# Two transformer blocks on one core: the causal cut of self attention's transposed probabilities by GpSimd's index select instead of mask matmuls

## The chip, the cores and the metric

One core of a Trainium2 chip runs one program. The metric is device time in microseconds (us); lower is better. Times of the kernel before: 393.66, 394.11 and 394.67 us, median 394.11 us.

## The reference, cut to what matters

Two layers work on `x` of (2, 512, 128): a cross attention to a context of 154 tokens, a block with causal self attention and a mixture of four experts, a second cross attention, and a mixture of eight experts. The change touches only self attention, with 16 heads of 8 features:

```python
q = _rms(heads(wq), qn_w)
k = _rms(heads(wk), kn_w)
v = heads(wv)
scores = jnp.einsum('bhqd,bhkd->bhqk', q, k) * HD ** (-0.5)
causal = jnp.tril(jnp.ones((T, T), bool))
scores = jnp.where(causal[None, None], scores, -jnp.inf)
attn = jax.nn.softmax(scores, axis=-1)
ao = jnp.einsum('bhqk,bhkd->bhqd', attn, v).transpose(0, 2, 1, 3).reshape(B, T, C) @ wo.T
```

## The kernel before, in words

**Items and slots.** Each of the three attentions is cut into 8 items: a batch of 512 tokens and four heads. Self attention's items are numbered 8 to 15. An item is spread over slots of a fixed schedule, one head to a slot: `S_IN`, `T_IN`, `MAX_IN`, `V_IN` and `OUT_IN` (lines 168 to 172) say which item's part stands in a slot, and each engine's `attention_slot` issues its share. The order on each engine is this program order, and semaphores join the engines. In slot terms, self attention's item N has four T slots from `T_SLOT[N]`; its scores come six slots ahead (`LEAD`), its product with the values in the four slots behind, and its output a slot later. Items follow each other every four slots, so a slot of the steady part holds a head's S part of one item, a head's T part of an earlier one, and one tile of values of a still earlier one.

**S part.** `s_job` (line 959) forms a 128-row tile of scores, query by key, in order of widths 128, 512, 384, 256 (line 985), and adds the causal mask to its diagonal block with a matmul of the identity by `causal_b` (line 989). VectorE reduces each tile to its row maxima (line 1359); three PSUM banks turn. After four heads the maxima are split in three bf16 parts, transposed by TensorE (`maxima`, line 995), copied by ScalarE (line 745), and a DMA from ScalarE's queue puts them as rows into the stack `QA` (line 748).

**T part.** `t_job` (line 997) forms the scores again, transposed: key block j on the partitions, queries from 128j on, widths 512, 384, 256, 128 (line 1011). The rows of maxima in `QA` subtract the maximum in the same matmul, so its first one waits for that DMA. A second matmul adds the transposed mask to the diagonal block (line 1012). ScalarE takes the exponential into `PR` (line 735), which is double-buffered by item. The T banks are two, so the matmul of tile j waits for the exponential of tile j-2 (line 1009).

**Values.** `pass_v(N, tile)` (line 1026) multiplies key block `tile` of `PR` by the values, four heads side by side in one PSUM bank (line 1047, eight matmul records). Tile 0 waits for all of the item's exponentials (line 1030) and for the copy of the item before out of the bank, ScalarE's `O` copy (line 721, line 1032). In TensorE's slot the values stand behind the second of four S/T steps (line 1072). `heads_to_rows` (line 1058) transposes the copied item at the end of a slot.

**Side work.** Other stages run in the same slots: the projections of batch 1 before and beside item 8's T part (`prep_self(1)`), and the output projection, normalisation and gate of batch 0 beside the T parts of items 13 and 14 (`ffn0_in(0)`, lines 712, 946, 956). A slot without S work keeps its T and value parts; the last item's values stand in slots without S and T work, between the first hidden matmuls of the experts (line 1175).

**GpSimd's queue** (line 575 on) holds, in order: fills at the start; a third of the DMAs that stack batch 0's queries and keys (`self_stacks(0)`, line 417); `rows_of_self(0)` (line 624); four small copies; `self_stacks(1)`, six DMAs; `rows_of_self(1)`; two adds into `X` (line 644), needed by the experts' outputs (line 1559); and DMAs for the second cross attention. SP's queue issues the other two thirds of the stacking DMAs.

Of the kernel before, what the change touches and what calls it, by code (L numbers as in the profile page):

```python
# [39 lines left out]
ALU = mybir.AluOpType  # L40
# [3 lines left out]
P = 128  # L44
# [152 lines left out]
def build(nc, early, late, consts, vecs, bs1, ws2, b2, bs2, bv, rscale, pad_mask, sub_mask, x, out):  # L197
    with ExitStack() as ctx:
# [135 lines left out]
        s_mm, s_max = sem("s_mm"), sem("s_max")  # L334
        nparts_ready, nrows_mm, nrows_ready = sem("nparts_ready"), sem("nrows_mm"), sem("nrows_ready")
        max_rows = sems("max_rows", 2)
        t_mm, probs = sem("t_mm"), sem("probs")
        pv_mm, o_ready = sem("pv_mm"), sem("o_ready")
        oT_mm, ao_ready = sem("oT_mm"), sem("ao_ready")
        aoT_mm, aoT_ready, wo_mm, wo_used = sem("aoT_mm"), sem("aoT_ready"), sem("wo_mm"), sem("wo_used")  # L340
# [20 lines left out]
        def t_jobs(layer, hh):  # L361

            if layer == SELF:
                return [(j, P, P * j, sum(S - P * i for i in range(j))) for j in range(TB)]
            return [(0, P, 0, 0), (1, P, 0, S)] if hh == 3 else [(0, P, 0, 0)]

        REST_AT = S

        S_PER = [4 * len(s_jobs(l)) for l in range(3)]
        T_PER = [sum(len(t_jobs(l, hh)) for hh in range(4)) for l in range(3)]  # L370
# [203 lines left out]
        @block.gpsimd  # L574
        def _(pool):
            fills = [0]

            def fill(view, value, last=True):
                ins = nc.gpsimd.memset(view, value)
                if last:  # L580
                    fills[0] += 1
                    ins.then_inc(pool_fills, 1)

            def zero_rows(stack):

                fill(stack.bitcast(F32), 0.0)

            zero_rows(KS[:, K0_AT:K0_AT + K0_N])
            zero_rows(QA[:, 0:H * S])

            pool.wait_ge(rows_ready[T_CROSS0], 1)
            zero_rows(QA[:, H * S:])
            pool.wait_ge(pool_fills, fills[0])
            fill(VR[:, :, :, :], 0.0)
            pool.wait_ge(pool_fills, fills[0])
            for i in range(4):
                fill(VR[KR * i:KR * i + KR, :, :, KR * i + HD], 1.0)
                pool.wait_ge(pool_fills, fills[0])
            fill(V0[:, :, :, HD], 1.0, last=False)
            fill(V1[:, :, :, HD], 1.0)  # L600
            pool.wait_ge(pool_fills, fills[0])
            zero_rows(K1f[:, :])
            pool.wait_ge(pool_fills, fills[0])
            zero_rows(KS[:, 0:K0_AT])
            zero_rows(KS[:, K0_AT + K0_N:])
            pool.wait_ge(pool_fills, fills[0])
            fill(w_tail[:, :], 0.0)
            pool.wait_ge(pool_fills, fills[0])
            fill(tail[64:P, :], 0.0)
            pool.wait_ge(pool_fills, fills[0])  # L610
            fill(VS[:, :, :, HD], 1.0)
            pool.wait_ge(pool_fills, fills[0])
            fill(tail[96:97, :], 1.0)

            def self_stacks(b):
                for k in (SP_SELF + 2 * b, SP_SELF + 2 * b + 1):
                    stack_dmas(pool, k, range(3), POOL_COPIES)

            def rows_of_self(b):

                pool.wait_ge(rstd_ready[N_SELF], b + 1)
                ts = tiles(b)
                for by, op in ((mv[:, ts, 0:1], ALU.subtract), (sm[:, RSTD, ts].unsqueeze(2), ALU.mult)):
                    nc.gpsimd.tensor_tensor(Y[:, ts, :], (X if op == ALU.subtract else Y)[:, ts, :],
                                            by.to_broadcast([P, TB, D]), op).then_inc(y_normed, 1)
                    normed[0] += 1
                    pool.wait_ge(y_normed, normed[0])

            normed = [0]
            pool.wait_ge(pool_fills, fills[0])  # L630
            self_stacks(0)
            rows_of_self(0)
            pool.wait_ge(ctx_v, 1)
            pool.wait_ge(pv_mm, ITEMS)
            for i in range(4):
                rows = slice(KR * i, KR * i + KR)
                nc.gpsimd.tensor_copy(VR[rows, :, :, KR * i:KR * i + HD], V1R[rows, :, :, :]).then_inc(rest1_ready, 1)
            pool.wait_ge(rest1_ready, 4)
            self_stacks(1)
            rows_of_self(1)  # L640
            for b in range(B):

                pool.wait_ge(wo_used, b + 1)
                nc.gpsimd.tensor_tensor(X[:, tiles(b), :], X[:, tiles(b), :], Y[:, tiles(b), :], ALU.add)\
                    .then_inc(base_ready, 1)
            for b in range(B):
                stack_dmas(pool, SP_Q1 + b, range(3), POOL_COPIES)
# [285 lines left out]
        def _(pe):  # L933
# [63 lines left out]
            def t_job(N, hh, k):  # L997
                layer, b, g = place(N)
                h = 4 * g + hh
                if hh == k == 0:  # L1000
                    pe.wait_ge(max_rows[N % 2], 16 * (N // 2 + 1))
                    if N == 0:
                        pe.wait_ge(stack_fill, 16 * 4)
                        pe.wait_ge(maskt_ready, B)
                j, rows, q0, _ = t_jobs(layer, hh)[k]
                tj = t_index(N, hh, k)
                bk = T_BANKS[tj % 2]
                if tj >= 2:
                    pe.wait_ge(probs, tj - 1)
                if layer == SELF:  # L1010
                    mm(bank(bk, P, S - q0, q0), KSv[:, b, h, P * j:P * j + P], QAv[:, b, h, q0:S], start=True, stop=False)  # L1011
                    last = mm(bank(bk, P, P, q0), ident_b[:, :], causal_tb[:, :], start=False, stop=True)  # L1012
                else:
                    keys = K0[:, :, SC * b:SC * b + SC] if layer == CROSS0 else K1[:, :, SC * b:SC * b + SC]
                    if j == 0:
                        last = mm(bank(bk), keys[:, h if layer == CROSS0 else g, 0:P], QAv[:, b, h, :],
                                  start=True, stop=layer == CROSS1)
                    else:
                        for i in range(4):
                            last = mm(PS[KR * i:KR * i + KR, bk, :], keys[:, 4 * g + i if layer == CROSS0 else g, CR:SC],  # L1020
                                      QAv[:, b, 4 * g + i, :], start=True, stop=layer == CROSS1)
                    if layer == CROSS0:
                        last = mm(bank(bk), ident_b[:, :], msk_t[:, b, S * j:S * j + S], start=False, stop=True)  # L1023
                last.then_inc(t_mm, 1)

            def pass_v(N, tile):

                layer, b, g = place(N)
                if tile == 0:
                    pe.wait_ge(probs, t_index(N) + T_PER[layer])  # L1030
                    if N >= 1:
                        pe.wait_ge(o_ready, N)
                    if N == 2 * ITEMS:
                        pe.wait_ge(rest1_ready, 4)
# [26 lines left out]
            def attention_slot(slot):  # L1061
# [3 lines left out]
                for k in range(n):  # L1065
# [3 lines left out]
                        s_job(*S_IN[slot], k)  # L1069
                    if k < n_t:  # L1070
                        t_job(*T_IN[slot], k)
                    if k == 1 and slot in V_IN:
                        pass_v(*V_IN[slot])
                if slot in MAX_IN:
                    maxima(MAX_IN[slot])
# [659 lines left out]
```

## Time and profile before

| what | value |
|---|---|
| median of three runs | 394.11 us (393.66 to 394.67) |
| the profiled execution's own time | 393.63 us |
| its span | 391.8 us |
| PE (TensorE matmul) | 319.8 us, 82% of the span, 2146 instructions |
| DVE (VectorE) | 235.2 us, 60% |
| ACT (ScalarE) | 187.2 us, 48% |
| POOL (GpSimd) | 37.5 us, 10%, 49 instructions |
| chain that ended last | PE 52%, DVE 20%, ACT 11%, DMA 9% |

The profile lists instructions with start and duration in us from the span's start. Matmuls are pipelined: the duration of one includes its way through the array, so the next may start long before it ends, and the time that it takes from TensorE is the distance to the next start. Self attention's exponentials run from 131 to 226 us.

### The profile page before, as it was taken

Reading aid. Unit: us, or ns where it says so; the run is one execution under the profiler, and the core shown is the slowest. Engines: PE = TensorE matmul, PEld = TensorE weight load, DVE = VectorE, ACT = ScalarE, POOL = GpSimd, SP = SyncE. Lnnn points to the kernel's source line nnn. Section 1 sums busy time; section 2 is a strip of 40 time slices with the busy share of each in tenths; the row PEclk is TensorE's granted clock in tenths of the full one; section 3 lists DMA queues with packets and bytes.
Section 4 is the critical chain, followed back from the end, with each engine's and each line's share of the span. In section 5 each row is a group of like instructions: output and inputs, shape, how many; then the busy total and the mean of one; then the engine's idle time right before and its main releaser. Section 6 shows DMA issues by size and latency. Waiting matters only on the chain.

```text
span 391.8 us, 5941 instructions
## 1 busy us (share of the span) xinstructions
PE 319.8 (82%) x2146; PEld 173.1 (44%) x2172; DVE 235.2 (60%) x715; ACT 187.2 (48%) x391; POOL 37.5 (10%) x49
## 2 busy tenths in 40 slices
PE   4467889989567869999879887998986888889796
PEld 1236545544123434545534333483473344433664
DVE  6979756666158597777667013156178776853642
ACT  3140445558302666556564719408502656567330
POOL 8900000001400041000010001000100100000000
PEclk9856799999965999999999998999996899999689
DMA  7333450001600034000000000000300400000000
GB/s 217 104 92 95 124 206 4 2 4 24 195 25 1 0 102 146 3 2 3 1 3 3 2 0 2 0 2 0 104 17 4 117 9 3 3 2 0 2 27 27
DMA packets 16023, 16.42 MB, mean 42 GB/s; under 512 B 3278, under 2 KB 14651, under 8 KB 15995
## 3 DMA queue, kind: packets, MB, share of 16 engines
q1 hardware_dynamic: 13330, 13.38, 11.1%
q0 software_dynamic: 1440, 2.37, 2.4%
q10 hardware_dynamic: 1224, 0.30, 0.3%
q8 instruction: 17, 0.28, 0.3%
q14 instruction: 12, 0.09, 0.1%
HBM read 4.78 MB, written 0.52 MB: 14 GB/s over the span
## 4 chain that ended last, share of the span: by engine, by line
PE 52%; DVE 20%; ACT 11%; DMA 9%; issue 4%; SPq 3%; ACTq 1%; DVEq 0%
PE PS L1047 7%; PE PS L985 7%; DMA QA<-nrows 6%; DVE nmax L1359 4%; PE PS L1011 3%; PE PS L1179 3%; ACT PR L735 3%; SPq L417 3%; PE PS L1036 3%; PE PS L1251 3%; PE PS L1197 2%; PE PS L1175 2%; PE PS L946 2%; PE PS L1058 2%; PE PS L1207 2%
## 5 line engine op out<-in xcount | busy, mean ns | idle before, releaser
L1359 DVE TENSOR_REDUCE nmax<-PS 128x2 f32<-128x308 f32 (+4 forms) x256 | 113.4, 479 | 56.0 <-PE PS L989 32.5
L735 ACT ACTIVATE PR<-PS 128x512 f32<-128x512 f32 x208 | 96.0, 498 | 57.9 <-PE PS L1012 28.3
L985 PE MATMUL PS<-KS,QA 96*128 96x154 bf16 (+4 forms) x256 | 66.7, 294 | 14.1 <-DVE nmax L1359 7.3
L985 PEld LDWEIGHTS PS<-KS,QA 96*128 96x128 bf16 x256 | 27.0, 106 | 47.8 <-DVE nmax L1359 26.7
L1011 PE MATMUL PS<-QA,KS 128*128 128x384 bf16 (+3 forms) x116 | 33.5, 294 | 8.4 <-ACT PR L735 5.6
L989 PE MATMUL PS<-causal_b,ident_b 128*128 128x128 bf16 x128 | 30.2, 236 | 0.0
L1012 PE MATMUL PS<-causal_tb,ident_b 128*128 128x128 bf16 x128 | 27.9, 220 | 2.3 <-ACT PR L735 1.7
L987 PE MATMUL PS<-msk,ident_b 128*128 128x154 bf16 x128 | 25.5, 256 | 0.0
L721 ACT ACTIVATE O<-PS 128x512 f32<-128x512 f32 x24 | 14.3, 595 | 22.6 <-PE PS L1047 22.4
L1047 PE MATMUL PS<-PR,VS 128*9 128x512 f32 (+3 forms) x256 | 24.1, 449 | 1.0 <-ACT O L721 0.9
L879 ACT ACTIVATE PR<-PS 128x512 f32<-128x512 f32 x26 | 15.0, 598 | 19.3 <-PE PS L1175 9.7
L985 PE MATMUL PS<-K,QA 96*128 96x154 bf16 x128 | 19.3, 247 | 5.4 <-DVE nmax L1359 3.2
L417 POOL DMA_DIRECT2D QA<-parts x12 | 7.5, 625 | 169.6 <-ACT parts L707 164.8
L1381 DVE RECIPROCAL rden<-PS 128x16 f32<-128x16 f32 x24 | 6.2, 257 | 29.2 <-PE PS L1058 29.2
L1011 PEld LDWEIGHTS PS<-QA,KS 128*128 128x128 bf16 x128 | 12.5, 98 | 24.3 <-ACT PR L735 14.8
L1559 DVE SCALAR_TENSOR_TENSOR X<-PS,G,X 128x96 f32<-128x96 f32 x32 | 10.2, 318 | 19.2 <-PE PS L1197 18.4
L745 ACT ACTIVATE nrows<-PS 48x128 bf16<-48x128 bf16 x24 | 6.5, 269 | 31.1 <-PE PS L995 31.0
L1175 PE MATMUL PS<-yT,wl 128*128 128x512 f32 x36 | 19.3, 657 | 1.9 <-ACT PR L879 1.9
L1179 PE MATMUL PS<-PR,wl 128*128 128x512 f32 x40 | 18.5, 596 | 0.5 <-ACT PR L879 0.5
L985 PEld LDWEIGHTS PS<-K,QA 96*128 96x128 bf16 x128 | 10.8, 104 | 17.2 <-DVE nmax L1359 10.1
L1023 PE MATMUL PS<-msk_t,ident_b 128*128 128x512 bf16 x39 | 15.3, 393 | 3.5 <-DMA QA<-nrows 3.2
L1047 PE MATMUL PS<-PR,V 128*9 128x512 f32 x128 | 17.6, 622 | 0.0
(186 smaller groups left out, 515.9 us busy)
## 6 DMA issues: line engine op xcount, KB each, us to landing
QA<-parts SPq DMA_DIRECT2D x42, 128.0 KB
wl<-in_late SPq DMA_DIRECT2D x4, 665.5 KB, 6.6
QA<-parts POOLq DMA_DIRECT2D x12, 128.0 KB, 3.8
KS<-parts SPq DMA_DIRECT2D x12, 128.0 KB
KS<-parts POOLq DMA_DIRECT2D x6, 128.0 KB, 4.9
KS<-parts SPq DMA_DIRECT2D x9, 77.0 KB
cst<-in_consts SPq DMA_DIRECT2D x1, 552.0 KB, 5.2
X<-in_x SPq DMA_DIRECT2D x2, 256.0 KB, 4.5
```

What stands on the lines that cost most here:

```text
L417: e.dma_start(dst(at), src(part)).then_inc((stacked_by_pool if others == POOL_COPIES else stacked)[k], 16)
L735: nc.scalar.activation(PRv[0:rows, N % 2, head, at:at + S - q0], bank(T_BANKS[tj % 2], rows, S - q0, q0), ACT.Exp).then_inc(probs, 1)
L985: last = mm(bank(bk, P, w, w * i), q, keys, start=True, stop=layer == CROSS1)
L987: last = mm(bank(bk, P, w, w * i), ident_b[:, :], msk[:, b, t, :], start=False, stop=True)
L989: last = mm(bank(bk, P, P, P * t), ident_b[:, :], causal_b[:, :], start=False, stop=True)
L1011: mm(bank(bk, P, S - q0, q0), KSv[:, b, h, P * j:P * j + P], QAv[:, b, h, q0:S], start=True, stop=False)
L1012: last = mm(bank(bk, P, P, q0), ident_b[:, :], causal_tb[:, :], start=False, stop=True)
L1023: last = mm(bank(bk), ident_b[:, :], msk_t[:, b, S * j:S * j + S], start=False, stop=True)
L1047: last = mm(PS[32 * head:32 * head + HD + 1, PV_BANK, q0:S], v, PRv[0:rows, N % 2, head, at:at + S - q0], start=layer == SELF and j == 0, ...
L1175: last = mm(bank(bk), W(w, chunks[0]), yT[:, tokens(b)], start=True, stop=True)
L1179: last = mm(bank(bk), W(w, chunks[i]), HB[:, s, :], start=i == 0, stop=i == len(srcs) - 1)
L1359: nc.vector.tensor_reduce(nmax[:, N % 2, at:at + len(ts)], PS[:, S_BANKS[sj % 3], 0:w * len(ts)].rearrange("p (t k) -> p t k", k=w), AX.X, ...
```

## The change

The mask matmul of the T part is gone. ScalarE's exponentials of the T tiles are now unmasked on the diagonal blocks, and GpSimd sets the entries above the diagonal to zero in `PR`, by `affine_select` in place: for each head one instruction over the diagonal blocks of tiles 0 to 2 (3 x 128 elements per partition), and for an item one over the four heads' tile 3 (4 x 128). To put the blocks at one distance the tiles are laid out anew in `PR` (`SELF_AT`). A semaphore `causal_cut` counts the cuts; value tile 0 waits for the item's first four, tile 3 for its fifth. GpSimd's cuts of item 8 stand ahead of `self_stacks(1)`, those of items 9 and 10 ahead of `rows_of_self(1)`, and the rest ahead of the adds into `X`. In a self-attention slot with S or T work, TensorE's value part now stands behind the last of the four S/T steps and not behind the second; in the last item's slots without such work it stands where it stood. The mask matmul of the S part (line 989) stays.

```diff
-                return [(j, P, P * j, sum(S - P * i for i in range(j))) for j in range(TB)]
+                return [(j, P, P * j, SELF_AT[j]) for j in range(TB)]
...
+        SELF_AT = (2 * 3 * P, 0, 3 * P, 5 * P)
...
+            def cut_items(first, end):
+
+                def cut(block, n):
+                    nc.gpsimd.affine_select(block, block, [[0, n], [1, P]], ALU.is_ge, 0.0, 0, -1).then_inc(causal_cut, 1)
+
+                for N in range(ITEMS + first, ITEMS + end):
+                    for head in range(4):
+                        pool.wait_ge(probs, t_index(N, head, TB - 1))
+                        cut(PRv[:, N % 2, head, 0:3 * 3 * P].rearrange("p (j s) -> p j s", j=3)[:, :, 0:P], 3)
+                    pool.wait_ge(probs, t_index(N, 3, TB - 1) + 1)
+                    cut(PRv[:, N % 2, :, SELF_AT[TB - 1]:SELF_AT[TB - 1] + P], 4)
...
+            cut_items(0, 1)
             self_stacks(1)
+            cut_items(1, QUADS - 1)
             rows_of_self(1)
+            cut_items(QUADS - 1, ITEMS)
...
-                    mm(bank(bk, P, S - q0, q0), KSv[:, b, h, P * j:P * j + P], QAv[:, b, h, q0:S], start=True, stop=False)
-                    last = mm(bank(bk, P, P, q0), ident_b[:, :], causal_tb[:, :], start=False, stop=True)
+                    last = mm(bank(bk, P, S - q0, q0), KSv[:, b, h, P * j:P * j + P], QAv[:, b, h, q0:S], start=True, stop=True)
...
+                if layer == SELF and tile in (0, TB - 1):
+                    pe.wait_ge(causal_cut, (TB + 1) * (N - ITEMS) + TB + (tile == TB - 1))
+                elif tile == 0:
+                    pe.wait_ge(probs, t_index(N) + T_PER[layer])
                 if tile == 0:
-                    pe.wait_ge(probs, t_index(N) + T_PER[layer])
...
-                    if k == 1 and slot in V_IN:
+                    if slot in V_IN and k == (n - 1 if V_IN[slot][0] // ITEMS == SELF else 1):
                         pass_v(*V_IN[slot])
```

## Rows read from the trace of the kernel before

**Rows 1.** Busy by stretch: us, PE, PEld, DVE, ACT, POOL, granted clock, DMA share, GB/s.
```profile
156.00:189.00 33.00, 31.26 (x306) 16.35 (x311) 24.86 (x67) 21.02 (x56) 0.00 (x0) 1.00 0.01 3
```

**Rows 2.** Groups by line and shape: line 1012, the transposed mask matmul.
```profile
L1012 PE MATMUL PS<-causal_tb,ident_b 128*128 128x128 bf16 x128 | 27.9, 220 | 2.3 <-ACT PR L735 1.7 <-issue 0.2
```

**Rows 3.** The chain that ended last, 167 to 174 us: start, us, what.
```profile
167.39 0.98 PE PS L1047 x8
...
169.14 0.45 PE PS L1058 x4
...
170.47 0.76 PE PS L1047 x8
...
171.76 0.57 ACT PR L735 x2
...
173.13 0.55 PE PS L1047 x8
```

**Rows 4.** Timeline, TensorE and ScalarE, 167 to 179 us: start, us, engine, line.
```profile
167.32 1.05 PE L1047 MATMUL PS<-PR,VS 128*9 128x512 f32 x8
...
172.68 0.99 ACT L735 ACTIVATE PR<-PS 128x512 f32<-128x512 f32 x2 [0.36 <-PE PS L1012]
...
175.54 0.41 PE L1047 MATMUL PS<-PR,VS 128*9 128x128 f32 x8
...
177.29 0.38 PE L1011 MATMUL PS<-QA,KS 128*128 128x512 bf16 x1
177.51 0.22 PE L1012 MATMUL PS<-causal_tb,ident_b 128*128 128x128 bf16 x1
177.56 0.38 PE L985 MATMUL PS<-KS,QA 96*128 96x512 bf16 x1
...
178.00 0.22 PE L1012 MATMUL PS<-causal_tb,ident_b 128*128 128x128 bf16 x1
178.15 1.04 PE L1047 MATMUL PS<-PR,VS 128*9 128x512 f32 x8
```

**Rows 5.** Timeline, the way of the maxima and the copy of O, 174 to 178 us.
```profile
174.39 0.24 PE L995 MATMUL PS<-ident_b,nparts 128*48 128x128 bf16 x1
...
174.96 0.73 ACTq L748 DMA_DIRECT2D QA<-nrows  x1
...
175.74 1.63 ACT L735 ACTIVATE PR<-PS 128x512 f32<-128x512 f32 x4 [0.81 <-PE PS L1012]
...
177.27 0.59 ACT L721 ACTIVATE O<-PS 128x512 f32<-128x512 f32 x1
```

**Rows 6.** Timeline, from item 8's last T slots to item 9's first, 140 to 145 us.
```profile
140.26 0.64 POOL L417 DMA_DIRECT2D QA<-parts  x1 [26.30 <-ACT parts L707]
140.30 0.73 ACTq L748 DMA_DIRECT2D QA<-nrows  x1
...
144.91 0.39 PE L1011 MATMUL PS<-QA,KS 128*128 128x512 bf16 x1 [1.35 <-DMA QA<-nrows]
```

**Rows 7.** Timeline, side work in item 13's last T slot, 202 to 204 us.
```profile
202.29 1.60 ACT L735 ACTIVATE PR<-PS 128x512 f32<-128x512 f32 x4
...
203.42 0.61 PE L946 MATMUL PS<-cst,U 128*128 128x128 f32 x4
```

**Rows 8.** The chain that ended last, 205 to 227 us.
```profile
205.68 1.83 PE PS L1047 x8
...
208.73 0.79 PE PS L956 x8
...
226.17 1.04 PE PS L1047 x8
```

**Rows 9.** Timeline, value tile 0 of item 14.
```profile
217.49 1.04 PE L1047 MATMUL PS<-PR,VS 128*9 128x512 f32 x8
```

**Rows 10.** Timeline of GpSimd: a fill and an operation with two inputs.
```profile
2.83 3.52 POOL L579 MEMSET QA<- 128x4096 f32 x1
...
101.36 1.04 POOL L624 TENSOR_TENSOR Y<-Y,sm 128x512 f32<-128x512 f32 x1
```

More of the change, by code:

```diff
@@ L336, in build @@
         max_rows = sems("max_rows", 2)
-        t_mm, probs = sem("t_mm"), sem("probs")
+        t_mm, probs, causal_cut = sem("t_mm"), sem("probs"), sem("causal_cut")
         pv_mm, o_ready = sem("pv_mm"), sem("o_ready")
```

## The prediction

> **What bounds the kernel now.** I read the busy times by stretch first. In the even part of self attention TensorE has a matmul in flight 31.3 of 33.0 us at the full granted clock, VectorE works 24.9, ScalarE 21.0, GpSimd not at all [rows 1]. That looks like a bound on TensorE, but such time counts overlapped matmuls: the groups give the transposed mask 220 ns each, 27.9 us for 128 of them [rows 2], while in the timeline the next matmul starts 0.05 us behind it (177.51 to 177.56) [rows 4]. I take 0.06 us of issue for a matmul of 128 columns, so 128 of them are worth at most 7.7 us, and not 27.9.
>
> Then the chain that ended last. Through a slot it runs from the values over the T matmul to a short ScalarE piece (171.76, exponentials of 256 columns) and back to the next values [rows 3]. So the bound is a loop of TensorE and ScalarE. The values stand in its middle: while TensorE issues them, ScalarE does the two wide exponentials (0.98 us for 512 and 384 columns, starting at 172.68, so 0.49 from the first's start to the second's) [rows 4], and only the 256 one lies on the chain. From value tile 0 of one item to that of the next it takes 178.15 - 167.32 = 10.83 us [rows 4].
>
> **The change, part by part.** *The masks alone.* The chain passes three of the T part's four masks in a slot (behind t2, t0 and t1), so without them a slot would be 3 x 0.06 = 0.18 us shorter.
>
> *The values moved to the end of the slot.* This is the step that decides. Now t3, which waits for the exponential of t1, stands ahead of the values. From the start of the first exponential to the start of the values: 0.49 to the second one's start, 0.49 until it ends, 0.05 hand-over, and 0.15 from t3 to the values (178.00 to 178.15) [rows 4]: 1.18 us, all in the loop. Ahead of it, from the end of the values' issue: s0 and its mask 0.12, t0 0.38 [rows 4], hand-over 0.05: 0.55. The values' own issue is 0.98, 0.76 and 0.55 us for tiles 0 to 2 and the transposes of the output take 0.45 behind tile 0 [rows 3]. Slot by slot:
> - behind tile 0: 0.98 + 0.45 + 0.55 + 1.18 = 3.16;
> - behind tile 1: 0.76 + 0.55 + 1.18 = 2.49;
> - behind tile 2 the transpose of the maxima follows, and ScalarE's next exponential stands behind their copy and the DMA's issue: 175.74 - 174.39 = 1.35 [rows 5] in place of 0.55. 0.55 + 1.35 + 1.18 = 3.08;
> - behind tile 3 the copy of O must wait for the tile and stands ahead of the exponentials: 0.41 [rows 4] + 0.05 + 0.59 [rows 5] + 1.18 = 2.23.
>
> Sum 10.96 against 10.83: +0.13 an item. The masks' gain is eaten by the exponentials that are no longer covered. Four such steps (items 8 to 12): +0.5.
>
> *The ends of the run of values.* At the first item the values come 0.38 + 0.05 + 1.18 = 1.61 behind t0's start, where they come 0.86 behind now (177.29 to 178.15) [rows 4]: +0.75, once. Behind the last T slot nothing changes place. In the interval from item 14's tile 0 to item 15's (8.68 us now, 217.49 to 226.17) [rows 8, 9] no slot has S work, so 0.12 falls out of each: 3.04 + 2.37 + 2.16, and then 0.41 + 0.05 + 0.59 + 0.09 for O's copy: 8.71. +0.
>
> *The side work beside items 13 and 14.* At four slot ends in a row a side step now stands behind a value tile. In the last of them exponentials start at 202.29 and the side transposes at 203.42, 1.13 later [rows 7]; after, 1.18 + 0.41 = 1.59: +0.46. The one ahead is held by VectorE, so tile 2's 0.55 comes on top (+0.5). For the first two I work out +0.1 each, as in the even slots. Together +1.1; bounds 0 (if another step of the side work ends last) and +2.3 (all four tiles in full, 0.98 + 0.76 + 0.55 + 0.41 less masks). From item 13's tile 0 to item 14's it is 11.81 us now [rows 8, 9], with tile 0 at 1.83 us where it takes 0.98 elsewhere, and the gate's 0.79 [rows 8]. After: 0.98 + 0.45 + 0.79 + 0.55 + 1.18 = 3.95, then 2.49, 3.08 and 2.23 as above: 11.75, or 12.6 if tile 0 is again that slow. Bounds -0.1 and +0.8; I take about the middle, +0.3.
>
> *Item 8's T slots.* They have no values; side work sets their pace, and I take one to two masks a slot (0.06 to 0.12) as lying on its chain: -0.3 for four slots (0 to -0.7, three masks a slot).
>
> *GpSimd's queue.* `self_stacks(1)`, six DMAs, goes behind the cuts of item 8, from 140.3 [rows 6] to about 145. Its copies are wanted by item 12's S part six slots later, some 6 x 2.7 us: that covers the move of 5 us. It also clears the DMA engines while item 9's rows of maxima travel. These take 144.91 - 140.30 = 4.6 us, and TensorE sits 1.35 us idle for them [rows 6], while in the even part the same way from issue to t0 is 177.29 - 174.96 = 2.3 us [rows 4, 5]. SP's two thirds stay, so I take half of the idle, -0.7, between 0 and -1.35. `rows_of_self(1)` goes behind the cuts of item 10 and the two adds into `X` behind the last cut; what reads them (batch 1's residual, the experts' outputs at line 1559) stands behind all of self attention in program order, so they cost nothing.
>
> *The cuts.* No row shows `affine_select`. The nearest: a fill of 4096 columns in 3.52 us, 0.86 ns a column, and an operation with two inputs, 1.04 us for 512, 2.0 ns a column [rows 10]. One item has 2048 columns: 1.8 to 4.2 us of 10.9. I take the upper one, as the select must read and compare. The tightest place is the last item: from the end of its last head's second exponential the third ends 0.3 later and the cut may start; value tile 0 comes after 0.2 + 0.41 + 0.05 + 0.59 + 0.09 = 1.34. A cut of 384 columns has 1.0 us for itself there and takes 0.33 to 0.78: hidden. The cover is the values' late place and O's copy. In the even slots there are about 2 us. The bound above is open, see the rivals.
>
> By the Trainium skill, "GPSIMD Engine Reference", section on elementwise cycle accounting, data-dependent branching costs about 12 cycles an element, at 1.2 GHz an estimate of 10 ns a column; the rival below says what such a price would do. The same section gives simple loops about 1 to 2 cycles, which rows 10 bear out for fill and arithmetic.
>
> Sum: +0.5 +0.75 +1.1 +0.3 -0.3 -0.7 = **+1.65 us**. Against the profiled execution (393.63 us, 391.8 of span and 1.8 around it) that is 395.3; this execution is 0.5 below the median of 394.11, so against the median **395.8 us**.
>
> **The rivals.** A measurement of this kernel tells 0.3% (1.2 us) from no change.
> 1. *Faster: the small terms fall to their low ends.* The side work hides the tiles (0), the slow tile 0 gets its clock (-0.1), item 8 gains 0.7 and item 9's DMA wait goes (-1.35), while the even slots add 0.5 and the start 0.75: -0.9; with the even slots at 0, -1.4: 392.7. For it: the 1.35 us of idle is there, and moving six DMAs is what would end it. It decides if the side interval costs under 0.1. 0.13.
> 2. *Faster: the masks' time comes back.* If the exponentials stay covered in the new place, each of the 28 value slots saves 0.18: -5.0, 389.1. Against it: between t1 and t3 TensorE has s2, t2 and s3 to issue, under 0.7 us, against 0.98 of exponentials. 0.07.
> 3. *No change:* half of the way to each of rival 1's terms, 394.1. 0.13.
> 4. *Slower: the cut is late.* From 2.6 ns a column the last item's tile 0 waits for GpSimd (1.0 us for 384); each ns more adds 0.4 once, and from about 5 ns every item waits for its cuts: +0.5 to +4 on the forecast, 396.3 to 399.8. 0.15.
> 5. *GpSimd as the bound.* Past 5.3 ns a column (10.9 us over 2048) it sets the pace: at 10 ns an item takes 20.5 us, and eight items add 77 us: 471. 0.05. That is the page's price for branches; rows 10 lie far below.
>
> A fall of TensorE's clock I leave out: it is granted in full over 156 to 189 us [rows 1], and the loop doesn't leave longer gaps than now. That the select does not free TensorE is excluded: the matmul is gone and nothing takes its place.
>
> **How the numbers follow.** Forecast 0.47, its own range 394.4 to 397.5: the side work's bounds of -1.1 and +1.2 with some 0.4 for the others. Of it 0.20 lies within 1.2 us of the median, 0.27 above. With rival 3, within: 0.33. Above: 0.27 + 0.15 + 0.05 = 0.47. Below: 0.13 + 0.07 = 0.20. Range 391.8 to 399.6: it holds rival 1 and most of rival 4, and leaves out rivals 2 and 5 and tails.
>
> **What would show it.** From value tile 0 to value tile 0 of items 9 to 12 about 10.9 us, and in each slot both wide exponentials done before the values start. Value slots of about 3.2, 2.5, 3.1 and 2.2 us. PE busy lower by about 28 us with hardly a change in time. Cuts of 0.8 us (3 x 128) and 1.0 (4 x 128), no wait of line 1047 for GpSimd. Item 9's t0 idle for its DMA under 1.35 us. Wrong would be: items of 10.3 us, which means that the late place costs nothing; or value tiles that wait for GpSimd; or an interval from item 12's value tile 0 to item 13's that does not grow.

## The result, and the profile after

The changed kernel takes 401.3 us (400.66 to 404.55, four runs) against 393.9 before: ratio 1.0209, interval 1.0174 to 1.0243. Run once more beside other kernels (below, `a1_changed_again`) it took 400.05, ratio 1.0163 (1.0133 to 1.0192). It is slower by 6 to 8 us. The direction was forecast, the size not: 395.8 us was, with a range that ended at 399.6.

The page after, parts 1 and 4:

```profile
span 398.9 us, 5728 instructions
## 1 busy us (share of the span) xinstructions
PE 319.6 (80%) x2020; PEld 168.1 (42%) x2044; DVE 235.6 (59%) x715; ACT 188.7 (47%) x391; POOL 58.9 (15%) x89
...
PE 52%; DVE 21%; ACT 11%; DMA 6%; issue 4%; SPq 3%; ACTq 1%; another core or an unknown queue 1%; DVEq 0%
```

TensorE's busy time stays at 319.6 us, against 319.8 before, though 128 matmuls of 220 ns [rows 2] are gone, 27.9 us on paper. The forecast had it about 28 us lower, which was wrong. A mask's record lies almost wholly over its neighbours' records: in the even part the time with a matmul in flight falls only from 31.26 us [rows 1] to 30.11, in the same window (below). Elsewhere it rises, as some of the remaining matmuls became longer: from 4.69 to 5.41 us over 222 to 228 us.

The even part of the stage is as forecast. Timeline of the changed kernel, the value tiles from one item's tile 0 to the next's (the rows that answer [rows 4]):

```profile
170.16 1.04 PE L1065 MATMUL PS<-PR,VS 128*9 128x512 f32 x8
...
173.35 0.83 PE L1065 MATMUL PS<-PR,VS 128*9 128x384 f32 x8
...
175.85 0.62 PE L1065 MATMUL PS<-PR,VS 128*9 128x256 f32 x8
...
178.94 0.41 PE L1065 MATMUL PS<-PR,VS 128*9 128x128 f32 x8
...
181.10 1.05 PE L1065 MATMUL PS<-PR,VS 128*9 128x512 f32 x8
```

Slots of 3.19, 2.50, 3.09 and 2.16 us, 10.94 in all; worked out were 3.16, 2.49, 3.08 and 2.23, 10.96. Before it was 10.83 [rows 4].

The cuts, from the groups by line and shape:

```profile
L633 POOL TENSOR_SCALAR_AFFINE_SELECT PR<-PR 128x384 f32<-128x384 f32 x32 | 16.7, 521 | 91.7 <-ACT PR L751 91.7
...
L633 POOL TENSOR_SCALAR_AFFINE_SELECT PR<-PR 128x512 f32<-128x512 f32 x8 | 5.3, 657 | 0.0
```

521 and 657 ns: 1.06 ns for each further column, near the fill and not the operation with two inputs [rows 10]. The estimate from the Trainium skill's price for data-dependent branches, which I gave a rival of its own, is excluded. The Trainium skill, "GPSIMD Engine Reference", section "Performance pitfalls for Q7 kernels", puts compare-and-select bodies at 2.03 cycles an element and at 1.03 when two are unrolled. At the 1.2 GHz that the Trainium skill gives for GpSimd there, 1.06 ns is 1.3 cycles, an estimate, between the two and nearer the lower.

**Where the 7.1 us of span went.** I read the starts of value tile 0 of each self-attention item in both timelines:

```
                               before      after     change   forecast
tile 0 of item 8               145.78     148.15      +2.37      -0.25
item 8 -> 9                     10.69      11.04      +0.35      +0.13
9 -> 10, 10 -> 11, 11 -> 12     32.51      32.85      +0.34      +0.39
12 -> 13                        16.63      18.14      +1.51      +1.1
13 -> 14                        11.88      12.24      +0.36      +0.3
14 -> 15                         8.68      10.79      +2.11       0
tile 0 of item 15 to the end   165.63     165.69      +0.06       0
```

Five of the seven terms are met within about 0.4 us. Two miss by 2.6 and 2.1 us. The clock falls at both, but at item 8 this is only a part of the miss (see the account of the prediction). Busy time by stretch of the changed kernel (us, then PE, PEld, DVE, ACT, POOL, granted clock, DMA share, GB/s):

```profile
146.00:149.00 3.00, 2.88 (x17) 1.23 (x17) 2.24 (x6) 1.15 (x3) 2.99 (x6) 0.50 0.68 168
156.00:189.00 33.00, 30.11 (x251) 13.78 (x255) 24.37 (x68) 21.36 (x55) 10.05 (x17) 1.00 0.02 4
222.00:228.00 6.00, 5.41 (x25) 1.57 (x25) 0.55 (x2) 2.23 (x7) 1.04 (x2) 0.51 0.00 1
```

0.50 is 1.2 GHz, 1.00 is 2.4. Before, the first and the last of these stretches were granted in full (1.00). The last of them in the timeline:

```profile
222.42 1.90 PE L1065 MATMUL PS<-PR,VS 128*9 128x512 f32 x8
...
224.25 1.12 PE L1076 MATMUL PS<-cst,O 128*128 128x128 f32 x4
```

Value tile 0 takes 1.90 where it took 1.04 [rows 9] and the transposes 1.12; the next value tile comes 4.66 us behind, against 3.04 worked out.

At item 8 two more things show. Timeline, VectorE, GpSimd and TensorE:

```profile
140.24 0.52 POOL L633 TENSOR_SCALAR_AFFINE_SELECT PR<-PR 128x384 f32<-128x384 f32 x1 [3.39 <-ACT PR L751]
140.34 0.96 DVE L1365 TENSOR_TENSOR res<-f32T,parts 128x512 f32<-128x512 f32 x1
...
143.21 0.68 DVE L1365 TENSOR_TENSOR res<-f32T,parts 128x512 f32<-128x512 f32 x1
...
143.77 1.29 POOL L633 TENSOR_SCALAR_AFFINE_SELECT PR<-PR 128x384 f32<-128x384 f32 x2 [3.00 <-ACT PR L751]
143.92 0.64 DVE L1366 CAST parts<-res 128x512 bf16<-128x512 f32 x1
144.60 1.00 DVE L1367 TENSOR_TENSOR parts<-res,parts 128x512 bf16<-128x512 f32 x1
...
145.52 1.07 DVE L1377 TENSOR_REDUCE nmax<-PS 128x1 f32<-128x384 f32 x3
...
146.12 0.61 PE L1001 MATMUL PS<-KS,QA 96*128 96x512 bf16 x1 [2.40 <-DVE nmax L1377]
```

These are two passes of VectorE's split, one at 140.34 and one at 143.21. The first subtraction takes 0.68 us alone and 0.96 beside a cut; in the second pass the cast takes 0.64 and the second subtraction 1.00, where the kernel before has 0.43 and 0.69:

```profile
143.50 0.43 DVE L1348 CAST parts<-res 128x512 bf16<-128x512 f32 x1
143.97 0.69 DVE L1349 TENSOR_TENSOR parts<-res,parts 128x512 bf16<-128x512 f32 x1
...
145.20 0.38 PE L985 MATMUL PS<-KS,QA 96*128 96x512 bf16 x1
```

The row maxima of the scores being formed in these slots queue behind them on VectorE, and TensorE's scores (s1, the last row of either view) wait 2.40 us for those; the clock is low from 146 us on. The Trainium skill, "GPSIMD Engine Reference", key points, says that GpSimd shares its SBUF interfaces with VectorE and that instructions of VectorE with two SBUF inputs, or in a 2-port mode, contend with it. By that rule, the trace agrees for the two subtractions, which have two SBUF inputs; that the cast is in a 2-port mode no row says, only that it slows down too. The row maxima, which read PSUM, keep their 687 ns for 512 columns beside the cuts.

### The profile page after: what moved, and what is told of

Same layout as the page of the kernel before. It is cut to its first block, busy times and chain, and to the rows that moved or that the text cites. A ratio compares the mean times of both kernels' runs of the same rounds, so it can differ in the third digit from the quotient of the medians.

```text
span 398.9 us, 5728 instructions
## 1 busy us (share of the span) xinstructions
PE 319.6 (80%) x2020; PEld 168.1 (42%) x2044; DVE 235.6 (59%) x715; ACT 188.7 (47%) x391; POOL 58.9 (15%) x89
## 3 DMA queue, kind: packets, MB, share of 16 engines
q0 software_dynamic: 1440, 2.37, 2.5%
## 4 chain that ended last, share of the span: by engine, by line
PE 52%; DVE 21%; ACT 11%; DMA 6%; issue 4%; SPq 3%; ACTq 1%; another core or an unknown queue 1%; DVEq 0%
PE PS L1065 8%; PE PS L1001 7%; DVE nmax L1377 5%; PE PS L1027 4%; ACT PR L751 3%; DMA QA<-nrows 3%; PE PS L1197 3%; SPq L418 3%; PE PS L1054 3%; PE PS L1269 2%; PE PS L1215 2%; PE PS L1076 2%; PE PS L1193 2%; DVE parts L1366 2%; PE PS L962 2%
## 5 line engine op out<-in xcount | busy, mean ns | idle before, releaser
L1001 PE MATMUL PS<-KS,QA 96*128 96x154 bf16 (+4 forms) x256 | 67.5, 297 | 18.1 <-DVE nmax L1377 10.6
L1027 PE MATMUL PS<-QA,KS 128*128 128x384 bf16 (+3 forms) x118 | 35.9, 311 | 13.5 <-ACT PR L751 12.2
L633 POOL TENSOR_SCALAR_AFFINE_SELECT PR<-PR 128x384 f32<-128x384 f32 (+1 forms) x40 | 21.5, 548 | 91.7 <-ACT PR L751 91.7
L1065 PE MATMUL PS<-PR,VS 128*9 128x512 f32 (+3 forms) x256 | 25.3, 469 | 0.8 <-ACT O L737 0.8
```

The costliest lines, as they stand in the source:

```text
L633: nc.gpsimd.affine_select(block, block, [[0, n], [1, P]], ALU.is_ge, 0.0, 0, -1).then_inc(causal_cut, 1)
L1001: last = mm(bank(bk, P, w, w * i), q, keys, start=True, stop=layer == CROSS1)
L1027: last = mm(bank(bk, P, S - q0, q0), KSv[:, b, h, P * j:P * j + P], QAv[:, b, h, q0:S], start=True, stop=True)
L1065: last = mm(PS[32 * head:32 * head + HD + 1, PV_BANK, q0:S], v, PRv[0:rows, N % 2, head, at:at + S - q0], start=layer == SELF and j == 0, ...
```

## The experiments

Each was run beside the kernel before on one chip; ratios are to it, with their intervals.

**The values' place undone** (`e1_values_second`):

```diff
-                    if slot in V_IN and k == (n - 1 if V_IN[slot][0] // ITEMS == SELF else 1):
+                    if slot in V_IN and k == 1:
```

> The changed kernel with one part undone: the value tiles stand behind the second of four S/T steps again, the cuts stay with GpSimd. Theory (the late place costs, the cuts themselves are short): value tile 0 to value tile 0 of items 9 to 12 falls from 10.95 to 10.2 to 10.4 us, no value tile waits for a cut (the 384-column cut takes 0.52 us), TensorE keeps its clock beside item 14, and the time is 390 to 393 us. What stays of the loss is item 8's: VectorE's split slowed beside the cuts. Rival (the late place is needed, since the values would wait for the cuts): tile 0 waits for GpSimd in every item, time above 395.

394.94 us, ratio 1.0024 (1.0002 to 1.0046). The even items fell to 10.23 us as expected, and no even item's tile was held up by its cuts (the profile names the cut as releaser of some loads for tile 3, with the 0.21 us that tile 1 shows too). The time missed the expectation by 2 us, and so did the expected full clock beside item 14. Tile 0 of item 8 still came at 146.61, with the clock low from 145 to 149 us, and the clock was also low at 200 to 207 and 217 to 221 us. So the place costs 5 to 6 us (against 400.05 and 401.3), but putting it back does not bring the masks' gain.

**Only the place** (`e2_late_with_masks`): the same line in the kernel before, where `k == 1` becomes the last step, masks on TensorE.

```diff
-                    if k == 1 and slot in V_IN:
+                    if slot in V_IN and k == (n - 1 if V_IN[slot][0] // ITEMS == SELF else 1):
```

> The kernel before with one part of the change: value tiles behind the last S/T step, masks still on TensorE, GpSimd not used. Theory (the place is the main cost): items 9 to 12 take 10.95 + 4 x 0.12 = 11.4 us, the interval before the last item lengthens too, no slow split of VectorE at item 8; time 401 to 404 us. Rival (GpSimd's cuts are the main cost): 396 or less.

398.9 us, ratio 1.012 (1.0073 to 1.0168), no more than the changed kernel, though the masks are on the chain, and under the 401 to 404 us that I expected. The even items took 11.32 us (167.96 to 179.28), as worked out:

```profile
167.96 1.04 PE L1047 MATMUL PS<-PR,VS 128*9 128x512 f32 x8
...
179.28 1.05 PE L1047 MATMUL PS<-PR,VS 128*9 128x512 f32 x8
```

But tile 0 of item 8 came at 145.77, and from item 14's to item 15's it took 9.18 us, with the clock at full over 217 to 234 us. The first figure is not the same as before's 145.78 in meaning: this execution was 0.88 us ahead when item 9's rows were sent off (139.42 against 140.30), so the late place did cost item 8 0.87 us. What is absent when the masks stay is the low clock in both places; in this trace it falls only at 206 to 210 us, as it did at 204 to 208 in the kernel before. Neither theory foresaw that removing work from TensorE could itself cost.

**Cuts of one column** (`e3_small_cuts`), which leaves out most of the zeroing:

```diff
-                    nc.gpsimd.affine_select(block, block, [[0, n], [1, P]], ALU.is_ge, 0.0, 0, -1).then_inc(causal_cut, 1)
+                    nc.gpsimd.affine_select(block, block, [[0, n], [1, 1]], ALU.is_ge, 0.0, 0, -1).then_inc(causal_cut, 1)
...
-                        cut(PRv[:, N % 2, head, 0:3 * 3 * P].rearrange("p (j s) -> p j s", j=3)[:, :, 0:P], 3)
+                        cut(PRv[:, N % 2, head, 0:3 * 3 * P].rearrange("p (j s) -> p j s", j=3)[:, :, 0:1], 3)
...
-                    cut(PRv[:, N % 2, :, SELF_AT[TB - 1]:SELF_AT[TB - 1] + P], 4)
+                    cut(PRv[:, N % 2, :, SELF_AT[TB - 1]:SELF_AT[TB - 1] + 1], 4)
```

> The changed kernel with cuts of one column per block: it leaves out most of the zeroing above the diagonal, all waits and the order stay. Theory (beside the cuts VectorE's split of item 8's slots is slow, 1.0 us where it took 0.69, and the clock falls behind the wait): value tile 0 of item 8 comes 1 to 2 us sooner and the clock over 146 to 149 us may stay at the full level; even items stay at 10.95; time 398.5 to 400.5. Rival (place and clock alone): 401 as the changed kernel.

400.35 us, ratio 1.0183 (1.0119 to 1.0248). The slow split is gone:

```profile
143.36 0.68 DVE L1365 TENSOR_TENSOR res<-f32T,parts 128x512 f32<-128x512 f32 x1
144.07 0.43 DVE L1366 CAST parts<-res 128x512 bf16<-128x512 f32 x1
144.53 0.70 DVE L1367 TENSOR_TENSOR parts<-res,parts 128x512 bf16<-128x512 f32 x1
```

Tile 0 of item 8 came 0.9 us sooner (147.25), in an execution that was 0.42 us behind when item 9's rows were sent off, so the cuts' length had cost item 8 more than that. But the clock fell at 146 to 150 us all the same, and item 10's rows then came late: TensorE waits 1.25 us for their DMA at 158.60, and item 9's tile 0 stands at 160.28, behind the changed kernel's 159.19. The time hardly changed. The cuts' own length is not the whole loss; what is won by shortening them is lost again one item later.

**No masks and nothing in their place** (`e4_no_masks`), the kernel before less its transposed causal cut:

```diff
-                    mm(bank(bk, P, S - q0, q0), KSv[:, b, h, P * j:P * j + P], QAv[:, b, h, q0:S], start=True, stop=False)
-                    last = mm(bank(bk, P, P, q0), ident_b[:, :], causal_tb[:, :], start=False, stop=True)
+                    last = mm(bank(bk, P, S - q0, q0), KSv[:, b, h, P * j:P * j + P], QAv[:, b, h, q0:S], start=True, stop=True)
```

> The kernel before without the transposed mask matmuls and with nothing in their place: it leaves out the causal cut of the transposed probabilities. It gives what the masks are worth in the old order. Theory: three masks a slot lie on the chain, 0.18 us a slot: items 9 to 12 at 10.1 to 10.3 us, time 388.5 to 390.5. Rival (no more than issue time hidden beside ScalarE): within 0.5% of before, 392 to 394.

392.04 us, ratio 0.9953 (0.9929 to 0.9977), a miss for my expectation; it falls in the rival's 392 to 394, though not for the rival's reason. The even items take 10.20 us, 0.63 less each, which would make over 4 us. But item 8's tile 0 (146.72) takes 1.79 us, the interval to item 9's is 11.53 us where it was 10.69, and item 14's interval, from its tile 0 to item 15's, is 9.45 against 8.68 [rows 8, 9]. GpSimd cuts nothing here. So I formed a new theory: without the masks TensorE does less while it waits, and the clock falls in waits where it did not fall before.

**Waits filled.** Matmuls of a zero tile, in the slots where TensorE waits, into a bank that nobody reads then, or adding zero to the open sum of the values. They add nothing to the values.

```diff
+            FILLS = {(42, 3): 2, (43, 0): 6, (61, 1): 3, (62, 1): 5, (65, 1): 3, (66, 1): 3, (67, 1): 3, (68, 1): 3, (69, 1): 3, (70, 1): 3}
...
+                for _ in range(FILLS.get((slot, k), 0)):
+                    if spare or slot < 44:
+                        mm(bank(S_BANKS[2] if spare else PV_BANK), zero_b[:, :], ones_b[:, :], start=True, stop=True)
+                        continue
+                    for head in range(4):
+                        mm(PS[32 * head:32 * head + HD + 1, PV_BANK, :], zero_b[:, 0:HD + 1], ones_b[:, :], start=False, stop=False)
```

With the values second, the last six entries are `(65, 1): 3, (66, 1): 3, (68, 1): 1, (69, 1): 2, (70, 1): 2`.

In the changed kernel (`f1_after_fill`, and again `h1_after_fill_again`):

> The changed kernel with matmuls of a zero tile put where TensorE waits (slots 42, 43, 61, 62 and 65 to 70), into PSUM that nobody reads or adding zero; results are the same. Theory (the part of the loss that was not forecast is TensorE's clock, at 146 to 150 and 221 to 228 us, where the missing masks let it fall): the clock stays full in both stretches, item 14's interval falls from 10.8 to about 9 us and item 8's values take 0.98 and not 1.55; time 396.5 to 398.5 us. Rival (the fall is chance or comes from elsewhere, or the fills cost what they give): 400.5 or more.

> The changed kernel with the zero matmuls, once more. Theory (with the clock held item 14's interval is 8.85 us and not 10.4 to 10.8): again 8.8 to 9.0 us in the trace, and a time 1 to 4 us under the changed kernel, 397 to 400. Rival (the first trace was a lucky one): a fall of the clock between 200 and 230 us in this one too and a time of 400 to 401.

400.25 us, ratio 1.0145 (1.0105 to 1.0186), and 397.55, ratio 1.01 (1.0067 to 1.0133). Both traces have the full clock from 140 to 230 us, and both have item 14's interval at 8.85 us, where the changed kernel has 10.79 and 10.37 in its two traces. The second trace, by stretch and in the timeline:

```profile
146.00:149.00 3.00, 2.89 (x24) 1.07 (x22) 2.12 (x5) 1.72 (x5) 2.45 (x5) 1.00 0.73 169
...
222.00:228.00 6.00, 5.80 (x43) 2.28 (x39) 0.55 (x2) 3.72 (x10) 1.04 (x2) 1.00 0.01 3
```

```profile
221.00 1.04 PE L1082 MATMUL PS<-PR,VS 128*9 128x512 f32 x8
...
224.07 0.83 PE L1082 MATMUL PS<-PR,VS 128*9 128x384 f32 x8
```

Value tile 0 to tile 1 takes 3.07 us: worked out were 3.04. More TensorE work made the traced executions faster, by 3.7 us each against the changed kernel's first. By how much it does so in general is less sure: the medians are 400.25 and 397.55 with the fills, 401.3 and 400.05 without, so between nothing and 4 us. And the other three executions of `f1_after_fill` took 400.1 to 401.0 us at a mean granted clock of 0.931 to 0.935, above the 0.908 of the traced one with 397.0. What made them longer is not shown, and it is not a lower mean clock.

In the kernel before (`f3_before_fill`), as a control:

> The kernel before with the same zero matmuls, masks on TensorE. It tells whether fills alone give something. Theory: only the fall at 204 to 208 us is there to win, about 0.9 us, against some issue time: 393 to 394.5. Rival (fills help any kernel here alike): 391 or less.

394.77 us, ratio 1.0022 (1.0001 to 1.0042): nothing gained, though the trace has the full clock from 140 to 230 us. The control is not a clean one. At item 8 TensorE here waits for a DMA and not for the row maxima, so the six fills stand ahead of s1 (145.65 to 146.94) and tile 0 comes 1.1 us later after item 9's rows are sent off than before (6.62 against 5.48). From item 14's tile 0 to item 15's it takes 9.50 us and not 8.68. Against that the two intervals ahead are 0.5 shorter. So it shows that fills in these places give nothing in the kernel before, and not that a full clock is worth nothing there.

Without masks (`f4_no_masks_fill`, the fills added to `e4_no_masks`; the causal cut of the transposed probabilities is left out):

> The kernel before without the transposed masks and nothing in their place (it leaves out the causal cut of the transposed probabilities), with the zero matmuls. Theory: 28 slots x 0.16 us come back with the clock held, 389 to 390.5, and the difference to the run with the cuts (values second, filled) is what GpSimd's cuts cost, under 1.5 us. Rival: 392 as without fills.

390.87 us, ratio 0.9928 (0.9901 to 0.9956), 1.2 us under the same kernel unfilled, with intervals that overlap; just above the expected range.

With the cuts on GpSimd and the values second (`f2_second_fill`):

> Cuts on GpSimd, value tiles behind the second step as in the kernel before, and the zero matmuls in the waits. Theory (masks off the chain give 0.6 us an item, the clock took it back): items 9 to 12 at 10.2 us, clock full from 140 to 230 us, time 390 to 392, under the kernel before. Rival (the clock is not what took the gain): 394 to 395, as without the fills.

392.21 us (390.62 to 397.44), ratio 0.9954 (0.9929 to 0.998), just above the expected range, 2.7 us under the unfilled `e1_values_second`, and faster than the kernel before. This is the clearest of the pairs with and without fills, as the intervals do not meet. What is left against `f4_no_masks_fill` sits at items 8 and 9. The interval from item 8 to 9 takes 12.12 us and not 10.21, and the timeline shows why:

```profile
154.50 0.73 ACTq L765 DMA_DIRECT2D QA<-nrows  x1
...
158.83 0.39 PE L1028 MATMUL PS<-QA,KS 128*128 128x512 bf16 x1 [2.18 <-DMA QA<-nrows]
```

Item 10's rows of maxima take 4.3 us, the stacking DMAs having been moved towards them; [rows 6] had that wait one item earlier.

**Item 8 as it was.** It keeps its masks on TensorE, GpSimd's six DMAs their place; the cuts begin with item 9:

```diff
-            cut_items(0, 1)
             self_stacks(1)
...
-                    last = mm(bank(bk, P, S - q0, q0), KSv[:, b, h, P * j:P * j + P], QAv[:, b, h, q0:S], start=True, stop=True)
+                    last = mm(bank(bk, P, S - q0, q0), KSv[:, b, h, P * j:P * j + P], QAv[:, b, h, q0:S], start=True, stop=N > ITEMS)
+                    if N == ITEMS:
+                        last = mm(bank(bk, P, P, q0), ident_b[:, :], causal_tb[:, :], start=False, stop=True)
...
-                if layer == SELF and tile in (0, TB - 1):
-                    pe.wait_ge(causal_cut, (TB + 1) * (N - ITEMS) + TB + (tile == TB - 1))
+                if layer == SELF and N > ITEMS and tile in (0, TB - 1):
+                    pe.wait_ge(causal_cut, (TB + 1) * (N - ITEMS - 1) + TB + (tile == TB - 1))
```

Values second, filled (`g1_item8_masks_second_fill`):

> Item 8 keeps its transposed masks on TensorE and GpSimd's six stacking DMAs stay where they were; GpSimd cuts items 9 to 15; value tiles second, with the zero matmuls. Theory (the six moved DMAs reach into the time of item 10's rows of maxima, 4.3 us from issue to landing with 2.2 us of idle TensorE in the run with item 8 cut by GpSimd, and the cuts slow VectorE's split): item 9's interval falls from 12.1 to about 10.3 us, item 8's tile 0 comes near 146; time 389.5 to 391.5. Rival (nothing of this is on the chain): 392.2 as without.

390.93 us, ratio 0.9922 (0.9899 to 0.9946). From item 8's tile 0 to item 9's it is 10.22 us. This leaves nothing out, is 3 us faster than the kernel before, and about as fast as the one without any cut.

Values second, not filled (`g2_item8_masks_second`):

> The same without the zero matmuls. Theory: between, 391 to 393.5 us, with falls of the clock left at 200 to 220 us. Rival (the fills were what gave the gain over the values-second kernel, all 2.7 us of it): 394 to 395.

392.67 us, ratio 0.9969 (0.9943 to 0.9995), with the clock low at 199 to 206 and 216 to 220 us.

Values last, not filled (`g3_item8_masks_late`), beside the changed kernel again:

> The changed kernel, value tiles last, with item 8 as before: masks on TensorE, six stacking DMAs ahead of all cuts. Theory (2 to 2.5 us of the changed kernel's loss sit at item 8: slow split, a clock fall in the wait behind it): tile 0 of item 8 at 146 to 146.5 and not 148.15, no clock fall at 146 to 150; time 398.5 to 399.5. Rival (place alone): 401.

> The changed kernel once more, for a second trace beside the others on one chip. All theories: 400.5 to 402 us, even items 10.94 us. Theory (the clock falls in waits that the place makes longer): again a fall at 146 to 150 and at 221 to 228 us. Rival (those falls were chance): other places, and an interval of item 14 nearer to 8.7 than to 10.8 us.

397.73 us, ratio 1.0103 (1.0074 to 1.0132), against 400.05. By the medians item 8's share is 2.3 us. The two traces show less of it: 0.5 us at item 9's tile 0 (158.91 against 159.39) and 0.9 at item 15's; the rest stands behind self attention, where nothing differs in the program. The expectation of the clock was wrong: it fell at 147 to 150 us here too, behind a wait of 1.30 us for the rows' DMA, with item 8's masks in place. The second trace of the changed kernel has its falls at 147.6 to 151 and 219 to 226 us, near the first's, and item 14's interval at 10.37.

Values last, item 8 as it was, filled (`h2_item8_masks_late_fill`):

> Value tiles last, item 8's masks on TensorE and the six DMAs in their old place, and the zero matmuls: what is left is the late place and the missing masks of items 9 to 15. Theory: item 8's terms and the clock's are gone, the place's terms as forecast stay (0.75 + 4 x 0.13 + 1.1 to 1.5 + 0.3): 396 to 397.5 us. Rival (a further loss that the two don't explain): 398 or more.

396.49 us, ratio 1.0073 (1.005 to 1.0097), +2.9 us. Even items 10.95, item 12 to 13 17.70 (+1.07, forecast +1.1), 13 to 14 11.90 (+0.02, forecast +0.3), 14 to 15 8.86. With item 8's cuts and the clock's falls away, what should be left is the late place less the masks, 2.65 us by the forecast's terms 0.5 + 0.75 + 1.1 + 0.3. But the fills cost here too: they stand ahead of s1 at item 8 (144.84 to 146.13), which comes 6.31 us after item 9's rows are sent off, 1.4 later than before. The place's own terms in this trace, from item 8 to item 15's tile 0, are 0.76 - 0.23 + 0.35 + 1.07 + 0.02 + 0.18 = 2.15 us.

## Why the prediction was wrong in size

*The loop and the place.* Right in the main. The chain's new shape was worked out to 0.02 us an item, the side interval with 1.1 against 1.07 at full clock, the first item with 0.75 against 0.8 to 0.9. Together they are 2.15 us in the trace of `h2_item8_masks_late_fill`, against 2.65; that its time came out at +2.9 is partly luck, as 1.4 us of it are the fills' own.

*The masks' worth.* Right as a length of the chain in the even items: 0.63 us an item in `e4_no_masks`, where three masks in four slots, 0.72, were counted. In item 8's T slots, where -0.3 was taken, they are worth nothing: from item 8's first exponential to the sending of item 9's rows it is 9.16 us before, 9.15 in the changed kernel and 9.14 in `e4_no_masks`.

*The cut's price.* 0.52 us where 0.33 to 0.78 was bounded; no even item's value tile waited for its own cut. At the last item the cut had ended at 232.75 and O's copy, as worked out, held the tile until 233.21. The prediction reads rows 10 as bearing out 1 to 2 cycles for fill and arithmetic; at the same 1.2 GHz that holds for the fill (0.86 ns, 1.0 cycle), while the operation with two inputs (2.0 ns) takes 2.4.

*The step that failed first: "A fall of TensorE's clock I leave out".* I read the full clock over 156 to 189 us [rows 1] and argued that the loop leaves no longer gaps. That holds for the even part alone. At item 8, and in items 14 and 15, whose slots have no scores to form, the waits were already there, and [rows 8] even showed a value tile of 1.83 us, which is a low clock. Busy by stretch of the kernel before there:

```profile
204.00:207.00 3.00, 2.78 (x16) 0.78 (x14) 0.98 (x2) 2.15 (x4) 0.00 (x0) 0.50 0.00 0
```

I took that row for a price of +0.8 that might be kept or lost, and not as a sign that a little less work would bring more such stretches. In the first trace of the changed kernel the low clock costs about 3.8 us, an estimate from the same distances at full clock in the filled runs and, ahead of tile 0, in `a1_changed_again`: 0.6 ahead of item 8's tile 0, 0.6 behind it, 0.4 and 0.3 in the two intervals from item 12's to item 14's tile 0, 1.9 behind item 14's. By the medians, filling the waits gave 0 to 4 us in the changed kernel, 2.7 with the values second, 1.7 with item 8's masks kept and 1.2 without cuts.

That the missing masks bring the falls rests on which traces have them. Without the fills, all seven traces of kernels without the masks of all items, or of items 9 to 15, have a low clock at some time between 215 and 233 us, and the six of them other than `g2_item8_masks_second` also within 145 to 151; the two with the masks, `before` and `e2_late_with_masks`, have neither. Each is one execution, `g3_item8_masks_late` has the fall at item 8 although item 8's masks are there, and the kernel before has a fall of its own. So the link is supported, and why the clock falls in one wait and not in another stays open.

*The step that failed second: the term of item 8, -0.3 - 0.7.* The DMA of item 9's rows did come sooner: issued at 140.51, and the first exponential behind it started at 144.48, against 140.30 and 145.46 before. But that wait was not what held the chain. Right behind t0 stands s1, which waits for the row maxima, in the kernel before only 0.29 us behind (144.91 and 145.20). Us from the issue of item 9's rows to s1 and to value tile 0 of item 8, from the timelines:

```
                               s1      tile 0
before                         4.90    5.48
e4_no_masks                    4.83    5.37
e2_late_with_masks             4.88    6.35
e3_small_cuts                  4.84    6.32
g3_item8_masks_late            4.88    6.42
e1_values_second               5.62    6.58
changed kernel, first trace    5.61    7.64
changed kernel, again          5.62    7.03
```

Where no full cut runs here, s1 comes at 4.83 to 4.90, whether t0 waited 1.35 us for the DMA (before) or 0.46 (`e2_late_with_masks`): clearing the DMA could not bring the 0.7. Where the cuts run it comes at 5.61 or 5.62, since VectorE's split is slowed, 0.28 us in one pass and 0.21 and 0.31 in the next, and TensorE waits 2.40 us for the row maxima. I asked what the moved queue would clear, and neither what waits next to the DMA nor whether GpSimd, idle in this stretch before, would disturb VectorE. So the first trace's +2.37 at item 8's tile 0, in place of -0.25, is 0.2 of lateness from ahead of item 8, 0.7 of VectorE, 0.9 of the place (forecast 0.75) and 0.6 of low clock.

With these figures the two steps account for the first trace's 5.4 us above the forecast: 3.8 of clock, and 0.7 of VectorE with the 0.7 and 0.3 that never came; the other terms nearly cancel. In the medians the sizes are less sure. The differences to the kernel before are +2.9 us with the place and fills (`h2_item8_masks_late_fill`), +4.0 without the fills (`g3_item8_masks_late`, ratio 1.0103), +6.3 with item 8's cuts and DMAs too (`a1_changed_again`, 1.0163). The first and the others come from different sets, and the first step is about as large as the intervals. The spread between the two sets with the filled changed kernel (400.25 and 397.55) stays unexplained.

## What to carry to other kernels

When an edit takes matmuls from an engine that also waits, look for the stretches where it waits or where its clock is already low, and price them at both clocks; a mask matmul that costs 0.06 us may be worth more as work. Before a wait is counted as won, look what ends right behind it: here the scores that wait for the row maxima came 0.3 us behind those that wait for the DMA. Before an idle engine is given work, look up which instructions of its neighbours read or write the same memory at those moments. And where a step is moved so that another engine's result is in time, first measure whether it would have been in time anyway: the late place cost 5 us (397.73 against 392.67 with the values second, `g3_item8_masks_late` and `g2_item8_masks_second`) to cover a wait for a cut that took 0.5.

## What the runs showed of the hardware

An index select in place on GpSimd takes 0.52 us for 128 x 384 and 0.66 for 128 x 512 of float32. VectorE's subtraction of two SBUF tiles of 512 columns goes from 0.68 to 0.96 us beside it and a cast from 0.43 to 0.64, while its reductions out of PSUM keep their time. The same small DMA of item rows took 2.3 us from issue to its first matmul alone and 4.3 to 4.6 us beside stacking DMAs. And a kernel with 128 matmuls fewer had almost the same TensorE busy time (319.6 against 319.8 us): the masks' records lay over those of their neighbours, and longer records at the low clock filled the rest.
